# A two-layer graph network block on one core: two blocks of nodes summed in PSUM before each addition, and what moves with it

## The chip, the cores and the metric

One core of a Trainium2 chip runs the whole program. The metric is device time in microseconds (us) of one execution. Three runs of the kernel before took 1553.76, 1556.94 and 1557.53 us, median 1556.94.

## The reference, cut to what matters

```python
# x (3125, 256); src, dst (50000,), dst sorted, denser at low numbers; edge_weight (50000,)
h = segment_sum(edge_weight[:, None] * x[dst], src) @ W0.T + b0
x = layernorm(x + h)
x0 = out = x
for _ in range(5):
    agg = segment_sum(out[src], dst) / max(deg, 1)
    out = relu((0.1 * x0 + 0.9 * agg) @ W1)
return layernorm(x + out)
```

Nodes are handled in 25 blocks of 128 (NB = 25, the last half empty). Products run in fp16 as high and low halves.

## The kernel before, in words

**Weighted product.** First y = x W0^T is made for all blocks (high and low half, in SBUF). Then the adjacency is built as a dense matrix, window by window: a window is 16 destination nodes (WIN), 8 windows are one block d (WPB), 196 windows in all. A window takes one or more steps; a step handles two chunks of 128 edges (Q = 2). GpSimd picks the scalars of a chunk (L458); VectorE makes one-hot rows lo_rows and key_rows (L780, L782) and one scaled copy (L786); ScalarE makes three scaled copies (L556, L559); TensorE multiplies them, six matmuls of 400 columns a step (L1009, L1012, L1015), into PSUM: counts in one bank, weights in another, each pair of banks used by every other window. All further steps of a window share one set of rows (FURTHER). When a window is complete, ScalarE copies the high half of the weights to wadj (L569) and the counts to adj (L572), then makes its copies for the next window, in this order (block_windows of ScalarE calls copy_window, then weight_rows). VectorE makes the rows of the next window, then the low half of the weights of this one (L768), then adds a piece to h (L795).

A complete block of wadj (128 rows of 3200 columns, twice) is turned by 8 DMA transposes that SyncE issues (L351), into four slots wadjT. A piece is 3 or 4 node blocks (PIECES, 8 of them). TensorE multiplies one piece after each window (multiply_piece, L1035: three matmuls of 256 columns for a node block), two windows after the block is complete, into four PSUM banks of two node blocks each. VectorE adds each pair to h (add_piece, L795): 13 additions for each of the 25 blocks, 325 in all. There are two wadj tiles; ScalarE may write one again when SyncE says that its transposes have landed (wadj_free). The second wadj tile lies where blocks 0 and 1 of adj belong, so these two are written further on and go to DRAM and back (adj_scratch, L345 and L359). W1 is loaded on the same queue right after that return (L362), and ScalarE waits for it ahead of the first square root of the layernorm (L630, then L603).

The engines' programs are straight code for blocks 0 to 3, a hardware loop of five turns over four blocks each, then straight code for block 24 (4 windows). At the start of each block every engine loads the bounds of its windows into registers (load_block): four words, eight on GpSimd.

**Layernorm and first layer.** VectorE takes statistics by groups of five blocks (L826 on), ScalarE scales them (L608, L610), GpSimd makes the low half (L483), and TensorE begins to aggregate with each block as it comes, for the first two groups of columns together (L1110). x0 is turned (L1122) and copied (L618) between, through a ring of five. The degrees are summed by VectorE (L858), then TensorE (L1088, sum_degrees), then inverted (L868, L869).

**Layers.** Per layer, seven groups of 448 columns: 100 matmuls (L1110), mean and mixing on VectorE (L926, L928), the halves (ScalarE L655, VectorE L934), then the product with W1 (make_blocks, L1100), eight blocks into the next group's aggregation. In the last layer the result is added to h (L948) and normalized (layernorm: L826, L829, L831, ScalarE L603, L838 to L849) and stored.

```python
for k in range(n):                       # ScalarE, block_windows
    copy_window(place_, slot, k, pair, side, windows[k][0])
    weight_rows(pair + side, 1 - side, windows[k])
```

## Time and profile before

| | |
|---|---|
| profiled execution | 1556.3 us, its span 1554.4 us |
| median of three runs | 1556.94 us |
| TensorE busy | 1419.1 us (91%), 8448 matmuls |
| VectorE busy | 949.9 us (61%) |
| ScalarE busy | 612.7 us (39%) |
| GpSimd busy | 186.9 us (12%) |
| mean granted TensorE clock | 0.986 of full |

The spans of an engine's instructions are pipelined: a matmul is shown with 0.33 us though the next starts 0.17 us later, and "busy" is the union of such spans. So a start-to-start distance says what an instruction costs its engine, and a high busy share alone does not say that the engine is what others wait for.

### The profile page before, as it was taken

The numbers are of one execution on the slowest core, as the hardware profiler recorded it, in microseconds if no ns is written. First come the engines' busy times: TensorE is split into PE (matmuls) and PEld (weight loads), VectorE is DVE, ScalarE is ACT, GpSimd is POOL, SyncE is SP. The second block draws the span as 40 slices with busy tenths as digits, with TensorE's granted clock in tenths as the row PEclk, the third lists the DMA queues.
The fourth block names the chain that finished last, engine by engine and source line by source line (L and its number), as shares of the span: only waits on it lengthen the run. The fifth ranks groups of instructions, "written<-read, shape, count | busy, mean of one in ns | idle before, by whom it ended". The sixth has DMA issues, their size and how long they took to land.

```text
span 1554.4 us, 32013 instructions
## 1 busy us (share of the span) xinstructions
PE 1419.1 (91%) x8448; PEld 796.9 (51%) x8449; DVE 949.9 (61%) x2902; ACT 612.7 (39%) x1700; POOL 186.9 (12%) x729
## 2 busy tenths in 40 slices
PE   3777899999999989899888999999999999999996
PEld 2422455555555555555444555555555555555553
DVE  6566799999999989998836673221222221223344
ACT  1567777777777767676541011110111110110000
POOL 2422222222211111111210000000000000000000
PEclk9999999999999999999889999999999999999998
DMA  3000233333334344435230001101111101131003
GB/s 108 1 0 18 75 63 60 59 61 66 69 66 79 72 72 79 79 78 95 97 121 24 25 25 36 35 20 36 36 36 36 31 23 36 36 121 36 27 28 101
DMA packets 188828, 84.25 MB, mean 54 GB/s; under 512 B 161519, under 2 KB 187363, under 8 KB 188294
## 3 DMA queue, kind: packets, MB, share of 16 engines
q1 hardware_dynamic: 188678, 82.61, 22.6%
q8 instruction: 51, 0.84, 0.2%
q14 instruction: 99, 0.81, 0.2%
HBM read 31.85 MB, written 11.40 MB: 28 GB/s over the span
## 4 chain that ended last, share of the span: by engine, by line
PE 70%; DVE 11%; issue 8%; ACT 6%; ACTq 1%; DMA 1%; DVEq 1%; POOLq 0%; POOL 0%; SPq 0%
PE ps L1110 40%; PE ps L1012 6%; PE ps L1100 5%; PE ps L1015 5%; PE ps L1009 5%; PE ps L1035 5%; DVE h L795 3%; ACT lo_rows L556 2%; ACT wadj L569 2%; DVE lo_rows L780 1%; ACT adj L572 1%; DVE key_rows L782 1%; PE ps L502 1%; DVE lo_rows L786 1%; DVE inv L869 1%
## 5 line engine op out<-in xcount | busy, mean ns | idle before, releaser
L1110 PE MATMUL ps<-adj,xs 128*128 128x448 f16 x3500 | 680.3, 356 | 9.6 <-POOL xs L483 6.3
L1110 PEld LDWEIGHTS ps<-adj,xs 128*128 128x128 f16 x3500 | 345.0, 99 | 328.5 <-issue 17.3
L1035 PE MATMUL ps<-y,wadjT 128*128 (+2 forms) x1875 | 238.7, 273 | 11.9 <-DVE h L795 4.7
L1009 PE MATMUL ps<-key_rows,lo_rows 128*128 128x400 f16 x658 | 220.4, 335 | 29.7 <-DVE key_rows L782 19.9
L556 ACT ACTIVATE lo_rows<-lo_rows,scal 128x128 f16<-128x128 f16 x658 | 231.5, 398 | 29.1 <-DVE lo_rows L780 28.8
L1012 PE MATMUL ps<-key_rows,lo_rows 128*128 128x400 f16 x658 | 221.4, 336 | 22.8 <-ACT lo_rows L556 12.5
L926 DVE TENSOR_TENSOR mean<-ps,inv 128x448 f32<-128x448 f32 x70 | 43.7, 625 | 312.1 <-PE ps L1110 305.1
L655 ACT ACTIVATE hT<-x0T 128x448 f16<-128x448 f32 x70 | 40.4, 577 | 481.1 <-DVE x0T L928 481.1
L1015 PE MATMUL ps<-key_rows,lo_rows 128*128 128x400 f16 x658 | 219.8, 334 | 0.9
L1035 PEld LDWEIGHTS ps<-y,wadjT 128*128 128x128 f16 (+1 forms) x1875 | 174.1, 98 | 77.7 <-issue 27.1
L782 DVE TENSOR_SCALAR key_rows<-iota_key,scal 128x400 f16<-128x400 f16 x658 | 208.4, 317 | 0.2 <-issue 0.2
L795 DVE TENSOR_TENSOR h<-ps,h 128x512 f32<-128x512 f32 (+1 forms) x325 | 204.3, 660 | 5.8 <-PE ps L1035 5.8
L458 POOL TENSOR_TENSOR scal<-tab,win_key 128x4 f32 (+1 forms) x658 | 145.7, 224 | 513.4 <-ACT lo_rows L556 328.1
L780 DVE TENSOR_SCALAR lo_rows<-iota_lo,scal 128x128 f16<-128x128 f16 x658 | 163.2, 248 | 54.8 <-PE ps L1015 25.9
L569 ACT ACTIVATE wadj<-ps 128x400 f16<-128x400 f32 x196 | 98.8, 504 | 161.5 <-PE ps L1015 149.9
L559 ACT ACTIVATE lo_rows<-lo_rows,scal 128x128 f16<-128x128 f16 x329 | 129.4, 393 | 0.0
L1009 PEld LDWEIGHTS ps<-key_rows,lo_rows 128*128 128x128 f16 x658 | 64.1, 97 | 107.4 <-issue 50.6
L768 DVE TENSOR_TENSOR wadj<-ps,wadj 128x400 f16<-128x400 f32 x196 | 111.4, 568 | 12.6 <-ACT wadj L569 11.3
L1012 PEld LDWEIGHTS ps<-key_rows,lo_rows 128*128 128x128 f16 x658 | 64.1, 97 | 100.9 <-ACT lo_rows L556 71.3
L940 DVE SCALAR_TENSOR_TENSOR xs<-ps,xs 128x256 f16<-128x256 f32 x100 | 42.5, 425 | 108.4 <-ACT xs L659 108.4
L572 ACT ACTIVATE adj<-ps 128x400 f32 (+1 forms) x196 | 97.5, 498 | 0.0
L1100 PE MATMUL ps<-w1s,hT 128*128 128x256 f16 x750 | 90.2, 277 | 4.2 <-DVE hT L934 3.8
(125 smaller groups left out, 725.3 us busy)
## 6 DMA issues: line engine op xcount, KB each, us to landing
x0T<-x0T_scratch SPq DMA_DIRECT2D x35, 448.0 KB, 3.8
inv<-inv_scratch SPq DMA_DIRECT2D x28, 224.0 KB, 3.8
x_scratch<-h SPq DMA_DIRECT2D x5, 640.0 KB, 2.9
x0T_scratch<-x0T_ring SPq DMA_DIRECT2D x25, 128.0 KB, 2.2
h<-x_scratch SPq DMA_DIRECT2D x1, 3200.0 KB, 10.4
h<-in_x SPq DMA_DIRECT2D x1, 3072.0 KB
wadjT<-wadj SPq DMA_TRANSPOSE x192, 2.7
adj_scratch<-adj SPq DMA_DIRECT2D x1, 1600.0 KB, 5.7
```

What stands on the lines that cost most here:

```text
L458: nc.gpsimd.tensor_tensor(out=scal[:, s, q, :], in0=tab[:, chunk + q, :], in1=win_key[:, w, :], op=ALU.subtract).then_inc(scal_ready[s][q], 1)
L556: nc.scalar.activation(rows[:, q, 1, :], rows[:, q, 0, :], ACT.Copy, scale=scal[:, s, q, 2:3]).then_inc(wh_made[s][q], 1)
L569: nc.scalar.activation(wadj[slot][:, :, 0, bass.ds(column, WIN)], ps[:, WGT + side, 0:NB * WIN].rearrange("p (b j) -> p b j", j=WIN), ACT. ...
L780: nc.vector.tensor_scalar(rows[:, q, 0, :], iota_lo[:], scal[:, s, q, 1:2], None, ALU.is_equal).then_inc(lo_made[s][q], 1)
L782: nc.vector.tensor_scalar(key_rows[s][:, q], iota_key[:], scal[:, s, q, 0:1], None, ALU.is_equal).then_inc(key_made[s][q], 1)
L795: nc.vector.tensor_tensor(out=h[:, 2 * q:2 * q + n, :], in0=ps[:, L0B + q % 4, 0:n * D].rearrange("p (b c) -> p b c", c=D), in1=h[:, 2 * q ...
L1009: nc.tensor.matmul(ps[:, CNT + side, 0:NB * WIN], lo_rows[s][:, q, 0, :], keys, start=first, stop=True, skip_group_check=True)
L1012: nc.tensor.matmul(ps[:, WGT + side, 0:NB * WIN], lo_rows[s][:, q, 1, :], keys, start=first, stop=True, skip_group_check=True)
L1015: nc.tensor.matmul(ps[:, WGT + side, 0:NB * WIN], lo_rows[s][:, q, 2, :], keys, start=False, stop=True, skip_group_check=True).then_inc(ro ...
L1035: last = nc.tensor.matmul(to, wadjT[p % SLOTS][0:rows, b - PIECES[p][0], a, :], y[0:rows, d * 2 + c, :], start=(n == 0), stop=(n == 2))
L1100: last = nc.tensor.matmul(ps[:, ZL + b % NZL, 0:D], hT[:, k, a, at_:at_ + P], w1s[:, k, c, :], start=(n == 0), stop=(n == 3 * KC - 1))
L1110: last = nc.tensor.matmul(ps[:, AGG + n % 2 * 2 + k, 0:GW], xs[:, layer % 2, b, c, k * P:(k + 1) * P], adj[:, g * GH:(g + 1) * GH, b, :], ...
```

## The change

- Blocks are taken in twos. The products of both blocks of a pair with a node pair are summed in the same PSUM bank (start only at the first matmul of the bank, group check off) and VectorE adds once: 13 additions for each of 12 pairs and 13 for the last single block, 169 in all. A window is followed by one part: one piece of one of the two blocks. The matmuls stay 1875.
- wadj has four tiles. Three of them lie in the place of blocks 0 to 5 of adj, so six blocks (4800 KB) go to DRAM at block 6 and come back at the end.
- Registers: one word (two on GpSimd) is loaded for each two windows, where it is needed.
- Layernorm: statistics and scaling of a group follow each other; ScalarE scales all 25 blocks and only then copies x0 (turns begin after block 12, not 8). The degrees of groups 2 to 6 are summed two blocks into the next group. The first load of x0T is issued as soon as its blocks are stored.
- Last group of the last layer: aggregated one half of the features after the other, W1's product too, block 24 in a bank of its own, and each block's statistics follow its addition.

The diff, cut:

```diff
-    AWAY = 19
+    AWAY, NAWAY, NWADJ = 15, 6, 4
+    NTWO = NB // 2
+    def multiplied(two, p, i):
+        return two * 2 * NB + 2 * PIECES[p][0] + (i + 1) * len(PIECES[p])
@@ registers
-        eng.load(regs[1:1 + n * WPB // 2], ...)            # once a block
+    def block_bounds(eng, regs, d, n):
+        end = halves(eng, regs[WORDS - 1], MOST)[1]
+        for k in range(0, n, 2):
+            ends = halves(eng, regs[k // 2], MOST)
+            ...
+            yield end, ends[0], first[0]
+            yield ends[0], ends[1], first[1]
+            end = ends[1]
+            if k + 2 < n:
+                load_word(eng, regs, d, k // 2 + 1)
+            elif n == WPB:
+                load_word(eng, regs, d + 1, 0)
@@ SyncE
-            for d in range(NB - 1):
-                sp.wait_ge(wgt_copied, count(wgt_copied, (d + 1) * WPB))
+            for two in range(NTWO):
+                sp.wait_ge(wgt_copied, count(wgt_copied, (two + 1) * 2 * WPB))
+                if two == NAWAY // 2 - 1:
+                    sp.wait_ge(cnt_copied, count(cnt_copied, NAWAY * WPB))
+                    sp.dma_start(adj_dram, adj[:, 2 * AWAY:2 * (AWAY + NAWAY)]...).then_inc(adj_spilled, 16)
+                for j in range(2 * WPB):
+                    p, i = j // 2, j % 2
+                    ...
+                    sp.dma_start_transpose(wadjT[j % SLOTS]..., wadj[(two * 2 + i) % NWADJ]...)
+            for b in range(NB):
+                store_x0T(b)
+                if b == GW // P + XR:
+                    load_x0T(0, 0)
@@ ScalarE
-            for n in range(NB // G):
-                scale_blocks(n)
-                ...
-                copy_x0(x0_copies(n))
+                scale_blocks(range(n * G, n * G + 2))
+                if n + 1 < NB // G:
+                    deviation(n + 2, G)
+                scale_blocks(range(n * G + 2, (n + 1) * G))
+            copy_x0(range(NB))
@@ VectorE
-                    if k >= 3 and before >= 1:
-                        add_piece(d - 1, k - 3)
-                    elif k < 3 and before >= 2:
-                        add_piece(d - 2, k + 5)
+                    step = second * WPB + k
+                    ahead = 1 if step >= 4 else 2
+                    if step % 2 == 0 and (not isinstance(two, int) or two >= ahead):
+                        add_piece(two - ahead, (step - 4) // 2 % WPB)
...
+                add_piece(NTWO, p)
+                if p == 4:
+                    group_statistics(0)
+                elif p == 5:
+                    scale_group(0)
...
+                        if n == LAYERS * NG - 1:
+                            low_half(k)
...
+                            if g == NG - 1:
+                                last = nc.vector.bn_stats(stat[:, b - blocks[0], :], h[:, b, :])
@@ TensorE
-                    if k >= 2 and before >= 1:
-                        multiply_piece(d - 1, k - 2)
-                    elif k < 2 and before >= 2:
-                        multiply_piece(d - 2, k + 6)
+                    step = second * WPB + k
+                    ahead = 1 if step >= 2 else 2
+                    if not isinstance(two, int) or two >= ahead:
+                        part = (step - 2) % (2 * WPB)
+                        multiply_piece(two - ahead, part // 2, part % 2)
...
-            LAG, APART = 8, 3
+            LAG, APART = 12, 3
...
-                        if layer == 0 and b == NB - 2:
-                            sum_degrees(g)
-                        if b == 8:
+                        if 3 <= n <= NG and b == 2:
+                            sum_degrees(n - 1)
+                        if b == (14 if 3 <= n <= NG else 8):
...
+            for k in range(KC):
+                for b in range(NB):
+                    ...
+                    aggregate(layer, b, (g,), (k,))
+            for k in range(KC):
+                pe.wait_ge(mean_lo, 2 * (layer * NG + g) + k + 1)
+                for b, at_ in last_blocks:
+                    ...
+                    last = make_half(b, at_, k)
```

## Rows read from the trace of the kernel before

**Rows 1.** Busy time by stage; columns: stretch, length, engines, PE clock, DMA, GB/s

```profile
core 0: us, PE busy (x) PEld busy (x) DVE busy (x) ACT busy (x) POOL busy (x), PEclk, DMA share, GB/s
92.10:727.90 635.80, 579.04 (x3621) 322.24 (x3621) 578.83 (x2067) 455.08 (x1334) 139.88 (x628) 1.00 0.34 65
...
756.40:819.40 63.00, 52.12 (x256) 28.50 (x256) 35.93 (x86) 32.17 (x76) 16.30 (x24) 0.87 0.34 112
819.40:851.20 31.80, 28.23 (x149) 15.45 (x150) 18.04 (x28) 4.42 (x10) 0.00 (x0) 0.89 0.11 29
851.20:1534.10 682.90, 682.45 (x3894) 380.43 (x3892) 230.07 (x459) 73.88 (x163) 0.00 (x0) 1.00 0.13 41
```

**Rows 2.** The page's costliest groups: the additions to h

```profile
L795 DVE TENSOR_TENSOR h<-ps,h 128x512 f32<-128x512 f32 (+1 forms) x325 | 204.3, 660 | 5.8 <-PE ps L1035 5.8
```

**Rows 3.** Timeline of windows with one step; start, length, engine, line, count, [idle before]

```profile
656.74 12.88 SPq L351 DMA_TRANSPOSE wadjT<-wadj  x6
...
657.59 0.50 ACT L569 ACTIVATE wadj<-ps 128x400 f16<-128x400 f32 x1 [1.00 <-PE ps L1015]
...
662.35 0.50 ACT L569 ACTIVATE wadj<-ps 128x400 f16<-128x400 f32 x1 [0.61 <-PE ps L1015]
...
663.13 0.69 ACT L556 ACTIVATE lo_rows<-lo_rows,scal 128x128 f16<-128x128 f16 x2
...
663.59 0.34 PE L1012 MATMUL ps<-key_rows,lo_rows 128*128 128x400 f16 x1
...
664.73 0.50 ACT L569 ACTIVATE wadj<-ps 128x400 f16<-128x400 f32 x1 [0.61 <-PE ps L1015]
664.87 1.51 PE L1035 MATMUL ps<-y,wadjT 128*128 x12 [0.27 <-DVE h L795]
...
667.52 0.51 ACT L569 ACTIVATE wadj<-ps 128x400 f16<-128x400 f32 x1 [1.03 <-PE ps L1015]
```

**Rows 4.** Timeline of one window with two steps

```profile
290.09 0.50 ACT L569 ACTIVATE wadj<-ps 128x400 f16<-128x400 f32 x1 [0.91 <-PE ps L1015]
...
293.54 0.50 ACT L569 ACTIVATE wadj<-ps 128x400 f16<-128x400 f32 x1 [0.81 <-PE ps L1015]
```

**Rows 5.** Line L569, all its instructions: shortest, median, longest ns, first and last start

```profile
L569 ACT ACTIVATE wadj<-ps x196: 504/504/506, 92.1 to 725.6; 128x400 f16<-128x400 f32 x196
```

**Rows 6.** DMAs issued from 187 to 189.3 us: count, size, us to landing

```profile
adj_scratch<-adj SPq DMA_DIRECT2D x1, 1600.0 KB, 5.7
wadjT<-wadj SPq DMA_TRANSPOSE x1, 6.6
```

**Rows 7.** The page's DMA issues

```profile
h<-x_scratch SPq DMA_DIRECT2D x1, 3200.0 KB, 10.4
...
adj<-adj_scratch SPq DMA_DIRECT2D x1, 1600.0 KB, 6.9
...
w_raw<-in_L_gnn_W SPq DMA_DIRECT2D x1, 256.0 KB, 7.2
```

**Rows 8.** Line L351, SyncE's transposes: ns of the issue (shortest, median, longest)

```profile
L351 SPq DMA_TRANSPOSE wadjT<-wadj x192: 1209/1212/2902, 150.3 to 731.7; - x192
```

**Rows 9.** Timeline, from the last products to the first aggregation

```profile
745.50 0.62 ACT L630 ACTIVATE w1s<-w_raw 128x512 f16<-128x512 f32 x1
746.13 1.28 ACT L603 ACT_TABLE_LOAD   x1
...
754.18 0.17 DVE L881 SCALAR_TENSOR_TENSOR shift<-mean_var,rstd 128x5 f32<-128x5 f32 x1
...
756.43 16.60 PE L1110 MATMUL ps<-adj,xs 128*128 128x448 f16 x72 [6.26 <-POOL xs L483]
```

**Rows 10.** Timeline, two waits of TensorE in the first layer

```profile
819.44 7.91 PE L1110 MATMUL ps<-adj,xs 128*128 128x448 f16 x32 [3.31 <-DVE x0T L928]
...
846.82 0.55 PE L1088 MATMUL ps<-halves_sum,ones_layers 128*128 128x448 f16 x2 [3.53 <-DVE halves_sum L858]
```

**Rows 11.** Timeline, the end of the program

```profile
1537.93 5.30 PE L1100 MATMUL ps<-w1s,hT 128*128 128x256 f16 x24 [3.75 <-DVE hT L934]
...
1545.16 0.38 DVE L829 BATCH_NORM_AGGREGATE mean_var<-stat 128x2 f32<-128x6 f32 x4
```

More of the change, by code:

```diff
@@ L79, in gnn_resnorm_kernel @@
     Y_IN = NB - 3
-    y_start = adj_end - Y_IN * YBLOCK
+    y_start = adj_end - Y_IN * YBLOCK - P * 4
     y, y_end = place("y", (P, 2 * NB, D), F16, y_start)
-    for d in range(2, NB):
-        assert d - 2 >= Y_IN or y_start + (d - 2) * YBLOCK >= adj_start + (d + 1) * BLOCK
-    AWAY = 19
-    assert adj_start + (AWAY + 2) * BLOCK <= y_start
+    for d in range(4, NB):
+        end = adj_start + (d + 1) * BLOCK - (BLOCK // 2 if d == NB - 1 else 0)
+        assert y_start + (d - d % 2 - 4) * YBLOCK >= end - (BLOCK if d % 2 == 1 else 0)
+        assert y_start + (d - d % 2 - 2) * YBLOCK >= end
+    AWAY, NAWAY, NWADJ = 15, 6, 4
+    assert adj_start + (AWAY + NAWAY) * BLOCK <= y_start and NAWAY == 2 * (NWADJ - 1)
     NWU = -(-N // WIN)
@@ L105, in gnn_resnorm_kernel @@
     wadj0, o = place("wadj0", (P, NB, 2, P), F16, y_end)
-    wadj1, wadj1_end = place("wadj1", (P, NB, 2, P), F16, adj_start)
-    assert wadj1_end <= adj_start + 2 * BLOCK
-    wadj = [wadj0, wadj1]
+    wadj, end = [wadj0], adj_start
+    for i in range(1, NWADJ):
+        t, end = place(f"wadj{i}", (P, NB, 2, P), F16, end)
+        wadj.append(t)
+    assert end <= adj_start + NAWAY * BLOCK
     lo_rows = [place("lo_rows0", (P, Q, 3, P), F16, o)]
@@ L273, in gnn_resnorm_kernel, with window_registers @@
     MOST = NWP * NCH // Q
-    def window_registers(eng, name):
-        return [eng.alloc_register(f"{name}{i}") for i in range(1 + WPB)]
+    WORDS = WPB // 2
+    def window_registers(eng, name, chunks=False):
+        return [eng.alloc_register(f"{name}{i}") for i in range((2 if chunks else 1) * WORDS)]
     def halves(eng, word, most):
@@ L465, in block_windows @@
             def block_windows(d, n):
-                windows = load_block(pool, regs, d, True)
-                for k in range(n):
-                    window_scalars(d * WPB + k + 1, d * (WPB // 2) + (k + 1) // 2, 1 - k % 2, windows[k])
+                for k, window in enumerate(block_bounds(pool, regs, d, n)):
+                    window_scalars(d * WPB + k + 1, d * (WPB // 2) + (k + 1) // 2, 1 - k % 2, window)
             with pool.Fori(0, NB - 1) as d:
@@ L789, in onehot_steps, with add_piece @@
                 all_steps(dve, pair, side, window, one_step)
-            def add_piece(d, p):
+            def add_piece(two, p):
                 for q in PAIRS[p]:
                     n = min(2, NB - 2 * q)
-                    dve.wait_ge(l0_done, count(l0_done, d * NB + 2 * q + n))
+                    last = 2 * q + n - 1
+                    done = (multiplied(two, p, 0) + last + 1 - PIECES[p][0] if not isinstance(two, int) or two < NTWO else
+                            (NB - 1) * NB + last + 1)
+                    dve.wait_ge(l0_done, count(l0_done, done))
                     nc.vector.tensor_tensor(out=h[:, 2 * q:2 * q + n, :],
@@ L827, in statistics @@
                 link(last)
+            def statistics(blocks, n):
+                w = len(blocks)
                 for j, b in enumerate(blocks):
@@ L1089, in sum_degrees, with make_half @@
                 last.then_inc(deg_summed, 1)
+            def make_half(b, at_, k):
+                for n, (a, c) in enumerate(((0, 0), (0, 1), (1, 0))):
+                    last = nc.tensor.matmul(ps[:, z_bank(b), 0:D], hT[:, k, a, at_:at_ + P], w1s[:, k, c, :],
+                                            start=(k == 0 and n == 0), stop=(k == KC - 1 and n == 2), skip_group_check=True)
+                return last
             def make_blocks(layer, g):
@@ L1096, in make_blocks, with aggregate @@
                         pe.wait_ge(out_added, b + 1 - NZL)
-                    n = 0
                     for k in range(KC):
-                        for a, c in ((0, 0), (0, 1), (1, 0)):
-                            last = nc.tensor.matmul(ps[:, ZL + b % NZL, 0:D], hT[:, k, a, at_:at_ + P], w1s[:, k, c, :],
-                                                    start=(n == 0), stop=(n == 3 * KC - 1))
-                            n += 1
+                        last = make_half(b, at_, k)
                     last.then_inc(out_done, 1)
-            def aggregate(layer, b, groups):
-                for k in range(KC):
+            def aggregate(layer, b, groups, halves=range(KC)):
+                for k in halves:
                     for c in range(2):
```

277 lines of the change are left out of this document (148 added, 129 removed).

## The prediction

> **What bounds the kernel now.** The times by stage come first. The window stage takes 635.8 us, with TensorE and VectorE both shown 91% busy [rows 1]. From 756.4 to 851.2 us, the start of the layers, TensorE's clock is 0.87 and 0.89; after that, to 1534.1, it is busy 682.45 of 682.90 us at full clock [rows 1]. So the layers proper are full and can give nothing; time can come from the windows, from the joint between the two parts, and from the end.
>
> In the window stage I read start-to-start distances. In a window with one step ScalarE starts its copy of the weights at 662.35 and again at 664.73: 2.38 us [rows 3]. The distance closes over four things. Two copies take ScalarE to 663.13 (0.78); its first scaled copy for the next window lets TensorE start L1012 at 663.59 (0.46); the rest of that window's matmuls and a semaphore lead to the next copy at 664.73 (1.14) [rows 3]. ScalarE had waited 0.61 us for TensorE, so neither is full, yet together they are a ring, and VectorE's additions and TensorE's pieces are not in it. With two steps the same ring takes 3.45 us (290.09 to 293.54) [rows 4]. Most of the 196 windows [rows 5] after block 3 sit at 2.38, or at 3.45 to 3.6. Adding up what each start-to-start distance of L569 has above these two, from block 2 on, gives about 27 us: some 10 where the hardware loop turns, 17 elsewhere. That 17 is all that a shorter VectorE can reach while the ring stands, and the change leaves the ring as it is: same copies, same order.
>
> **The change, part by part.**
>
> *Half the additions.* 325 become 169; 156 times 0.66 us is 103 us of VectorE busy time [rows 2]. I cost it at almost nothing: the ring hides it. If the ring were not what bounds, up to that much would come back (first rival). What it does reach: where a piece of 12 matmuls follows, TensorE waits 0.27 us for an addition and the next distance is 2.79 instead of 2.38 [rows 3]. That is 0.41 us about once a block; now it comes once in two blocks, with a second 12-matmul part beside it that costs perhaps 0.1. 22 x 0.41 less 11 x 0.51 is **3 us** gained. Small delays in windows of two steps (3.5 to 3.6 for 3.45) should shrink too: **2 us** by guess, between 0 and 9 (the remainder of the 17).
>
> *Register loads.* At a block's start ScalarE's idle time is 1.00 us instead of 0.61 [rows 3]: four words and their unpacking make it 0.39 late. Now one word comes each two windows. The trace shows no one-word load. From below, it fits in the 0.61 us that ScalarE waits anyway, and the 0.39 vanishes (22 x 0.39 is 8.6 gained); from above, it costs the 0.39 that four words cost, 92 times, 36 us, less the 8.6. I take the lower end, since a quarter of the work meets a slack larger than the whole excess, and count **5 us**, as TensorE's and VectorE's loads are not seen apart.
> The Trainium skill has rules on either side. "DMA: Bandwidth & Descriptors" (Latency and other measured facts) gives a register load from memory a floor of about 600 ns: by that, splitting one load into four multiplies the cost, and the sum would go to the slower rival below. "Runtime: NRT & Kernel Launch" (Instruction fetch mechanics) has about 200 ns for each register, by which a word costs a quarter and stays hidden. No row here parts the two.
>
> *Waiting for two blocks.* Block 1 is now without pieces, 75 matmuls fewer; they filled gaps of the ring, so nothing is gained there. They turn up behind the last window, where nothing hides them: below.
>
> *4800 KB to DRAM instead of 1600.* The transposes are queued behind: the first one after the old spill landed after 6.6 us, the spill after 5.7 [rows 6], so it follows 1.3 us behind (0.4 us later issue). For the size I use the slope of the loads, 10.4 less 6.9 us for 1600 KB more [rows 7]: 5.7 + 7.0 is 12.7 us; thrice the old time, 17.1, is the upper bound. From the transposes' issue (656.74) to the first piece (664.87) is 8.1 us [rows 3]; with two steps in each of three windows (3.45 for 2.38) 11.3. TensorE then waits, with all windows behind it: 12.7 + 1.3 - 0.4 - 11.3, some 2.3 us, up to 6.7; I take **3 us lost**.
> Windows in all: 3 + 2 + 5 - 3 = 7 us gained.
>
> *The tail.* After the last window there were 63 matmuls of whole blocks, now 138 (46 node blocks). At 0.11 us (a piece of 12 takes 1.51, one of 9 some 0.36 less, 0.12) that is 8 us more. SyncE issues a transpose in 1.21 us [rows 8], longer than a part of 9 takes, so the last ten parts go at 1.25: another 1.5 us. Then the return of adj: 4800 KB, 6.9 + 7.0 = 13.9 us (upper bound 20.7) [rows 7], and W1 behind it, as now (7.2 behind 6.9) [rows 7]. ScalarE needs W1 before the first square root. Counted from the last window's end (727.9): last transposes landed +16.8, return issued +17.2, W1 there +31.4. Then the copy and the table load (0.62 and 1.28) [rows 9], root and scales 1.3, and as before 2.25 us from L881 to L1110 (754.18 to 756.43) [rows 9]: first aggregation at +36.9. It was at 756.43, +28.5. **8.4 us lost**; if W1 came in time, about 4; with the return at 20.7 us, 15.
>
> *Start of the layers.* From 756.4 to 851.2 TensorE did 304 aggregating matmuls, 42 of W1, 50 turns and 9 for degrees; at full-clock prices (0.19, 0.117, 0.11, 0.19) 70 us of work in 94.8. 25 are lost in waits and at the lower clock (0.87 and 0.89 of 2.4 GHz, stretches at 1.2) [rows 1]. The change takes out the wait for x0T (3.31 us at 819.44) and for the degrees (3.53 at 846.82) [rows 10], each followed by matmuls at 1.2 GHz, and the alternation of scaling and copying on ScalarE, which made TensorE stop twice for about 4 us. It leaves: the first 3 us at low clock; a wait at block 12, when the third turn needs a copy that ScalarE makes only after all 25 blocks (25 x 1.0 us plus a wait of 2.5 for the second group, so about 3.5 us, and 1.6 of low clock after it); short waits between three turns in a row, 3; and 2 for the inverse of the second group's degrees. 13 of 25 remain: **12 us gained**, between 6 and 18.
>
> *Layers.* Same work, full engine: 0.
>
> *The end.* The last products began at 1537.93, 3.75 us after the last aggregation, took 5.30 us at 1.2 GHz, and the aggregate statistics came at 1545.16 [rows 11]. Now half of the products is done in the wait, the second features' mean and halves take 2.7, and each block costs 0.9 for addition and statistics: 1534.1 + 2.8 + 0.5 + 3.6 = 1541.0. **4.2 us gained**.
>
> **Sum:** 7 - 8.4 + 12 + 4.2 = 14.8. Against the profiled execution, 1556.3 us (0.6 below the median), this is 1541.5; I say 1541.
>
> **The rivals.**
> 1. *VectorE is the bound.* For it: 91% busy, as TensorE. Then half the additions give until TensorE's own work is the limit: some 508 of 636 us at 0.167 and 0.107 a matmul. Halfway there, 70 us: 1475. Against it: the ring closes to 0.01 us and distances are equal after one and after two additions. Chance 0.06.
> 2. *Slower: the loads aren't hidden.* ScalarE, in the ring, loads a word ahead of every second window; if each adds its cost to the ring, 92 times, the gain of 5 is gone and the change breaks even at 9.8 / 92 = 0.11 us a load; at 0.16 it is slower by a measurable amount. At 0.39 [rows 3] it is 36 - 10, so 1582. For it: a four-word load was seen late; the fixed part of a load may be most of it. Chance 0.10. The first of the two pages above is this rival's rule.
> 3. *The joint takes back what the layers' start gives.* The spill and return at their upper bounds (7 and 15 lost), windows 7 for the rest, layers' start 12, end 4: 1555, no change to be told. It needs DRAM transfers that don't gain from size; against it the 3200 KB load at 10.4 us. Chance 0.12.
> My forecast has 0.72, with some 0.02 of it too small to tell.
>
> **Numbers.** A measurement can tell about 0.3%, 4.7 us, from none. Faster: forecast 0.70, rival 1, and 0.02 of rival 3: 0.78. Same: 0.02 and 0.08: 0.10. Slower: rival 2 and 0.02 of rival 3: 0.12. The range reaches down by the rest of the windows' 17 us and the upper bound of the layers' start (1523), up to rival 3 and the near end of rival 2 (1558); it leaves out rival 1 and most of rival 2.
>
> **What would show it.** Right: 169 additions, and L569 still at 2.38 and 3.45 from start to start; ScalarE's idle before it at a block's start near 0.61; one stop of TensorE in block 6 behind the spill; L630 waiting for W1's DMA; the first aggregation some 37 us behind the last window; one wait of 3 to 4 us at the third turn of x0; 1541 for L829. Wrong: distances below 2.3 us (rival 1), or every second window longer by a fixed amount with "issue" ahead of it (rival 2), or two stops of 7 us and more at the spill and at the return (rival 3).

## The result, and the profile after

The changed kernel is slower: 1561.37 us (median of 10 runs, 1559.02 to 1565.19) against 1554.82 (10 runs, 1552.61 to 1557.53), a ratio of 1.0041 with a 95% interval of 1.0029 to 1.0053. The forecast was 1541, 14 us faster; 1561 is outside its range. The profiled execution took 1562.54 us, its span 1560.8.

Dividing both spans at the same four events shows where it went. "Windows" runs from the first to the last copy of weights by ScalarE, "joint" from there to the first aggregation, "layers" to the last aggregation, "end" to the end of the span.

| us | start | windows | joint | layers | end | span |
|---|---|---|---|---|---|---|
| before | 92.1 | 633.5 | 30.9 | 777.7 | 20.3 | 1554.4 |
| after | 93.1 | 646.1 | 42.6 | 763.3 | 15.7 | 1560.8 |
| after less before | +1.0 | +12.6 | +11.7 | -14.4 | -4.6 | +6.4 |
| forecast | 0 | -7 | +8.4 | -12 | -4.2 | -14.8 |

Three of four stages moved as forecast, within 3.3 us. The windows miss by 20 us. The page of the changed kernel has these two lines. The first gives packets, MB and share of queue q8; the second is the group of the additions:

```profile
q8 instruction: 87, 1.43, 0.4%
...
L847 DVE TENSOR_TENSOR h<-ps,h 128x512 f32<-128x512 f32 (+1 forms) x169 | 106.6, 661 | 16.7 <-PE ps L1108 16.7
```

The additions are 169, and 98 us of VectorE are gone against [rows 2]. The ring stands all the same. Here is the changed kernel's timeline of ScalarE in windows with one step (start, length, [idle before]):

```profile
684.75 0.50 ACT L610 ACTIVATE wadj<-ps 128x400 f16<-128x400 f32 x1 [0.62 <-PE ps L1084]
...
687.13 0.50 ACT L610 ACTIVATE wadj<-ps 128x400 f16<-128x400 f32 x1 [0.62 <-PE ps L1084]
...
689.51 0.50 ACT L610 ACTIVATE wadj<-ps 128x400 f16<-128x400 f32 x1 [0.62 <-PE ps L1084]
```

2.38 us each time, as in [rows 3], although VectorE now adds once or twice in every second window and not at all in those between. The line of q8 is the new thing. The page before has there:

```profile
q8 instruction: 51, 0.84, 0.2%
```

36 more packets of 16 KB (1.43 MB / 87) of code. It is TensorE's code: the built program before has 13,170 instructions of TensorE, 51.4 times 256, and the queue carries 51 packets. Counted from 200 to 735 us, where the loop runs, the queue has 12 packets before and 46 after; these are the lines of the DMA view, of the kernel before and of the changed one:

```profile
q8 instruction: 12, 0.20, 0.2%
```

```profile
q8 instruction: 46, 0.75, 0.6%
```

Narrowed to the turns, from 350 to 724 us, the same view of the kernel before has no line for q8 at all, and that of the changed kernel holds all 36:

```profile
q8 instruction: 36, 0.59, 0.7%
```

And this is TensorE's timeline of the changed kernel where its hardware loop turns for the first time, from the last piece of block 7 to the first windows of block 8:

```profile
362.50 1.15 PE L1108 MATMUL ps<-y,wadjT 128*128 x9
368.30 0.34 PE L1078 MATMUL ps<-key_rows,lo_rows 128*128 128x400 f16 x1 [4.66 <-issue]
368.48 0.46 PE L1081 MATMUL ps<-key_rows,lo_rows 128*128 128x400 f16 x1
368.73 0.54 PE L1084 MATMUL ps<-key_rows,lo_rows 128*128 128x400 f16 x1
...
371.73 0.46 PE L1084 MATMUL ps<-key_rows,lo_rows 128*128 128x400 f16 x1
```

TensorE waits 4.66 us for nothing that the profile shows ("issue"), and then its matmuls take 0.54 us for 0.33. The view by stretch tells why, in its clock column; stretches: the stop, what follows it, the time after:

```profile
362.50:368.30 5.80, 1.15 (x10) 0.79 (x9) 4.39 (x18) 2.63 (x8) 1.25 (x6) 1.00 0.85 86
368.30:372.00 3.70, 3.70 (x12) 1.72 (x13) 0.24 (x2) 0.00 (x0) 0.00 (x0) 0.54 0.02 4
372.00:380.00 8.00, 7.66 (x54) 4.79 (x53) 7.10 (x29) 6.36 (x20) 1.62 (x7) 1.00 0.27 53
```

The granted clock is 0.54 in the 3.7 us behind the stop: near 1.2 of 2.4 GHz. At the same place the kernel before waits once, for ScalarE, and goes on at full clock. Its timeline of TensorE there:

```profile
358.53 1.15 PE L1035 MATMUL ps<-y,wadjT 128*128 x9
360.89 0.34 PE L1009 MATMUL ps<-key_rows,lo_rows 128*128 128x400 f16 x1 [1.21 <-ACT adj L572]
361.23 0.34 PE L1012 MATMUL ps<-key_rows,lo_rows 128*128 128x400 f16 x1
361.45 0.34 PE L1015 MATMUL ps<-key_rows,lo_rows 128*128 128x400 f16 x1
```

ScalarE's copies give the price. Adding, for each of the four jumps back of the loop, the distances of the last window of a turn and the first two of the next gives 43.9 us before and 59.6 after: 15.7 us more, where the windows came out 19.6 above the forecast. TensorE's waits from 100 to 735 us, grouped, changed kernel (total, times, longest):

```profile
PE ps L1078 <- issue: 21.6, 13, 5.4
PE ps L1081 <- ACT lo_rows L597: 14.4, 22, 1.0
PE ps L1078 <- DVE key_rows L831: 7.8, 30, 0.6
PE ps L1108 <- DMA wadjT<-wadj: 3.1, 1, 3.1
```

and the line of the kernel before that answers to the first:

```profile
PE ps L1009 <- issue: 2.7, 11, 0.4
```

The fourth of these waits is the spill's stop in block 6. Its timeline: the first piece behind the 4800 KB, and its 12 matmuls at low clock (2.74 us for 1.47):

```profile
314.18 0.33 PE L1084 MATMUL ps<-key_rows,lo_rows 128*128 128x400 f16 x1
317.62 2.74 PE L1108 MATMUL ps<-y,wadjT 128*128 x12 [3.11 <-DMA wadjT<-wadj]
```

The joint of the changed kernel, in its timeline: the two DMAs, W1's copy, the table, the first aggregation:

```profile
760.79 0.34 SPq L395 DMA_DIRECT2D adj<-adj_scratch  x1
761.17 0.43 SPq L398 DMA_DIRECT2D w_raw<-in_L_gnn_W  x1
...
776.42 0.63 ACT L679 ACTIVATE w1s<-w_raw 128x512 f16<-128x512 f32 x1 [6.34 <-DMA w_raw<-in_L_gnn_W]
777.07 1.28 ACT L652 ACT_TABLE_LOAD   x1
...
779.62 0.17 DVE L938 SCALAR_TENSOR_TENSOR shift<-mean_var,rstd 128x5 f32<-128x5 f32 x1
...
781.87 8.30 PE L1186 MATMUL ps<-adj,xs 128*128 128x448 f16 x35 [7.21 <-POOL xs L524]
```

Its first layer, TensorE's timeline: the third turn of x0 and the wait for x0T:

```profile
807.91 0.41 PE L1198 MATMUL ps<-identf,h 128*128 128x128 f32 x2 [4.26 <-ACT x0T_ring L666]
...
837.95 2.25 PE L1186 MATMUL ps<-adj,xs 128*128 128x448 f16 x11 [1.69 <-DVE x0T L991]
```

And its end, the last products and the last statistics:

```profile
1544.97 1.47 PE L1167 MATMUL ps<-w1s,hT 128*128 128x256 f16 x12
1547.78 1.49 PE L1167 MATMUL ps<-w1s,hT 128*128 128x256 f16 x12 [1.34 <-DVE hT L980]
...
1551.59 0.38 DVE L882 BATCH_NORM_AGGREGATE mean_var<-stat 128x2 f32<-128x6 f32 x4
```

ScalarE waits 6.34 us for W1, which lies behind the 4800 KB; the wait for x0T shrank from 3.31 [rows 10] to 1.69; the last products are 12 at a time at full clock instead of 24 in 5.30 us [rows 11].

### The profile page after: what moved, and what is told of

It is laid out like the page before. It is cut to its first block, busy times and chain, and to the rows that moved or that the text cites. A ratio compares the mean times of both kernels' runs of the same rounds, so it can differ in the third digit from the quotient of the medians.

```text
span 1560.8 us, 32378 instructions
## 1 busy us (share of the span) xinstructions
PE 1419.4 (91%) x8448; PEld 795.4 (51%) x8449; DVE 875.0 (56%) x2746; ACT 611.7 (39%) x1700; POOL 187.2 (12%) x729
## 3 DMA queue, kind: packets, MB, share of 16 engines
q8 instruction: 87, 1.43, 0.4%
## 4 chain that ended last, share of the span: by engine, by line
PE 75%; issue 6%; DVE 6%; ACT 6%; DMA 3%; ACTq 1%; DVEq 0%; POOLq 0%; POOL 0%; SPq 0%
PE ps L1186 40%; PE ps L1108 8%; PE ps L1081 7%; PE ps L1084 6%; PE ps L1078 6%; PE ps L1167 5%; DMA wadjT<-wadj 2%; ACT lo_rows L597 2%; ACT adj L613 1%; DMA w_raw<-in_L_gnn_W 1%; ACT wadj L610 1%; PE ps L543 1%; DVE h L847 1%; DVE key_rows L831 1%; ACT xs L656 1%
## 5 line engine op out<-in xcount | busy, mean ns | idle before, releaser
L1186 PE MATMUL ps<-adj,xs 128*128 128x448 f16 x3500 | 673.3, 354 | 8.9 <-POOL xs L524 7.2
L1078 PE MATMUL ps<-key_rows,lo_rows 128*128 128x400 f16 x658 | 223.1, 339 | 40.8 <-issue 21.7
L1081 PE MATMUL ps<-key_rows,lo_rows 128*128 128x400 f16 x658 | 224.1, 341 | 23.4 <-ACT lo_rows L597 15.4
L1084 PE MATMUL ps<-key_rows,lo_rows 128*128 128x400 f16 x658 | 222.1, 337 | 1.0
L1078 PEld LDWEIGHTS ps<-key_rows,lo_rows 128*128 128x128 f16 x658 | 64.6, 98 | 124.4 <-issue 72.5
L847 DVE TENSOR_TENSOR h<-ps,h 128x512 f32<-128x512 f32 (+1 forms) x169 | 106.6, 661 | 16.7 <-PE ps L1108 16.7
L1081 PEld LDWEIGHTS ps<-key_rows,lo_rows 128*128 128x128 f16 x658 | 64.6, 98 | 100.5 <-ACT lo_rows L597 68.9
L1084 PEld LDWEIGHTS ps<-key_rows,lo_rows 128*128 128x128 f16 x658 | 64.8, 99 | 53.1 <-DVE lo_rows L835 11.1
## 6 DMA issues: line engine op xcount, KB each, us to landing
adj_scratch<-adj SPq DMA_DIRECT2D x1, 4800.0 KB, 14.9
```

What stands on the lines that cost most here:

```text
L847: nc.vector.tensor_tensor(out=h[:, 2 * q:2 * q + n, :], in0=ps[:, L0B + q % 4, 0:n * D].rearrange("p (b c) -> p b c", c=D), in1=h[:, 2 * q ...
L1078: nc.tensor.matmul(ps[:, CNT + side, 0:NB * WIN], lo_rows[s][:, q, 0, :], keys, start=first, stop=True, skip_group_check=True)
L1081: nc.tensor.matmul(ps[:, WGT + side, 0:NB * WIN], lo_rows[s][:, q, 1, :], keys, start=first, stop=True, skip_group_check=True)
L1084: nc.tensor.matmul(ps[:, WGT + side, 0:NB * WIN], lo_rows[s][:, q, 2, :], keys, start=False, stop=True, skip_group_check=True).then_inc(ro ...
L1186: last = nc.tensor.matmul(ps[:, AGG + n % 2 * 2 + k, 0:GW], xs[:, layer % 2, b, c, k * P:(k + 1) * P], adj[:, g * GH:(g + 1) * GH, b, :], ...
```

## The experiments

**What could make the loop's turn dear?** The built programs say where TensorE's loop lies. I count instructions from the program's start (a matmul counts two, its weight load and itself). The body has 1813 instructions before and 1812 after. It didn't grow, but it begins at instruction 2055 before (7 modulo 256) and at 1916 after (124 modulo 256), since the code ahead of it shrank. (The expectations below give the body as 1791, 1790 and, with the new loads, 1810. That count stopped at the start of the loop's last piece of straight code, 22 to 24 instructions too early: it is 1813, 1812 and 1834, and where they say how far the body reaches into the eighth block, 22 to 24 are missing. The starts are right.) Theory A: the body's place on blocks of 256 instructions, 16 KB, decides whether it is still at hand when the loop turns. Rival L: the register loads, 16 a turn instead of 4, make TensorE late. Rival S: the spill and what follows from it.

**First batch: moving the loop by executed instructions.** In TensorE's program, long before the loop (140 and 64 in the changed kernel, 118 in the kernel before):

```diff
+            for _ in range(140):
+                pe.sem_inc(pe_pad, 1)
             pe.wait_ge(edges_split, 1)
```

> The changed kernel with 140 semaphore increments put into TensorE's program long before its hardware loop, where it waits for the edges anyway; nothing else differs. They move the loop's first instruction from 124 to 7 modulo 256, where the kernel before has it. Theory A (the pages of the loop's code): the loop's body of 1790 instructions is fetched again in each turn since it lies otherwise on the 16 KB blocks in which code is fetched; then the four stops of 4 to 5 us at the turns go, q8 returns to some 50 instruction packets from 87, the joints (windows 0 and 1 of blocks 8, 12, 16, 20) return to some 8 us from 11 to 13, and the time is some 16 us less: 1545. Rival L (register loads, 16 a turn in place of 4, make TensorE late at the turn): nothing moves, 1561. Rival S (the longer spill and return alone): nothing moves either.

1562.77 us (4 runs), ratio to before 1.0053 (1.0033 to 1.0072): the time didn't move, where theory A expected 1545. But q8 fell to 51 packets, and the windows took 629.3 us (110.7 to 740.0) instead of 646.1: 16.8 less. The increments themselves had pushed the first window from 93.1 to 110.7, 17.6 us, and that hid it. The total alone would have killed the right theory.

> As the run before, with 64 increments in place of 140: the loop begins at 187 modulo 256 and its body touches 8 blocks of 256 instructions, as at 124 (at 7 it touches 8 as well, the last one barely: 7 + 1790 is 1797, five instructions into the eighth). Theory A in its simple form (what counts is where in a block the body begins and ends): the turns stay slow at this offset, 1561, with some 87 packets of q8. If the turns are fast here too, it isn't the offset but the loop's distance from something else. Rivals L and S: 1561 with both offsets.

1563.84 us (2 runs), ratio 1.0068 (1.0044 to 1.0093), q8 87, windows 644.1: slow turns at 187 as at 124.

> The kernel before with 118 such increments, which put its loop at 124 modulo 256, where the changed kernel has it. Theory A: the four turns are now slow in the kernel before as well: q8 rises from 51 packets to some 87, stops of 4 to 5 us at each turn appear, and the time rises by 10 to 16 us, to some 1568. Rivals L and S: 1555, as before.

1586.80 us (4 runs), ratio 1.0214 (1.0197 to 1.0232). q8 87 packets, windows 650.6 instead of 633.5, first window 13.7 us later. The kernel before, with no register load changed and the small spill, gets the slow turns: this speaks against L and S.

**The ring, by itself.** In ScalarE's program of the kernel before:

```diff
-                    copy_window(place_, slot, k, pair, side, windows[k][0])
                     weight_rows(pair + side, 1 - side, windows[k])
+                    copy_window(place_, slot, k, pair, side, windows[k][0])
```

> The kernel before with ScalarE's scaled rows for window w+1 put ahead of its copies of window w's products, so the ring of my prediction (ScalarE copies, then scales, then TensorE multiplies, then ScalarE copies) is open; VectorE's 325 additions are unchanged. If the ring sets 2.38 us a window, distances of one-step windows fall to what the next engine needs, VectorE or TensorE with 91% each: 2.2 to 2.3, some 10 to 20 us less in all, 1540. If VectorE is already the bound (rival 1 of the prediction), distances stay at 2.38 and the time at 1555.

1686.19 us, ratio 1.0861 (1.0843 to 1.0879): a plain miss. The distances of one-step windows are now mostly 3.47 and 2.88 in turn. The timelines of ScalarE and VectorE in that run show how they close:

```profile
668.99 0.48 ACT L569 ACTIVATE wadj<-ps 128x400 f16<-128x400 f32 x1
...
671.47 0.80 ACT L556 ACTIVATE lo_rows<-lo_rows,scal 128x128 f16<-128x128 f16 x2 [1.61 <-DVE lo_rows L780]
```

```profile
669.51 0.57 DVE L768 TENSOR_TENSOR wadj<-ps,wadj 128x400 f16<-128x400 f32 x1 [0.75 <-ACT wadj L569]
670.00 1.28 DVE L795 TENSOR_TENSOR h<-ps,h 128x512 f32<-128x512 f32 x2
671.19 0.25 DVE L780 TENSOR_SCALAR lo_rows<-iota_lo,scal 128x128 f16<-128x128 f16 x1
```

VectorE takes the rest of the weights only after ScalarE's copy, then its additions, then the rows that ScalarE's scaling needs, and the copy is now behind that scaling. The swap didn't open a ring, it closed one through VectorE, and in this one the additions count: two make 3.47, one makes 2.88. So the order of ScalarE's work, and not how busy an engine is, decides which operations are in the ring. That the original ring is what sets 2.38 is supported by this and by 2.38 staying with half the additions; it isn't shown, since a kernel with the ring truly open wasn't made.

**Second batch: moving the loop at no cost.** A branch over instructions that never run, just ahead of TensorE's first window:

```diff
-            window_products(0, 0, 0, load_first(pe, regs))
+            first_window = load_first(pe, regs)
+            with pe.If(first_window[0] > NCHP):
+                for _ in range(137):
+                    pe.sem_inc(pe_pad, 1)
+            window_products(0, 0, 0, first_window)
```

> The changed kernel with 137 instructions that are never executed (a branch over them) ahead of TensorE's first window, so that its loop begins at 7 modulo 256 as in the kernel before. The increments of the earlier runs were executed: they brought the loop to that place too, but delayed the first window by some 14 to 17 us, which hid what they gave. Theory A: windows (first to last copy of weights) 629 us as with the executed increments, not 646; q8 with some 50 packets; the time 1545, some 16 below the changed kernel and 0.6% below the kernel before. Rival L (register loads): 646 and 1561. If branching over the padding costs a fetch of its own, 1 to 5 us of the gain go there.

1542.86 us (4 runs, 1541.77 to 1543.77), ratio to before 0.9930 (0.9903 to 0.9958). Windows 627.0, q8 51. The distances at the four jumps back add up to 40.9 us instead of 59.6. From 353 to 718 us q8 has no packet. Its stages, windows, joint, layers and end:

```profile
92.60:719.60 627.00, 573.60 (x3530) 312.85 (x3530) 496.10 (x1902) 452.36 (x1330) 138.36 (x627) 1.00 0.34 68
719.60:762.20 42.60, 31.11 (x281) 23.88 (x279) 21.13 (x49) 12.44 (x20) 0.67 (x1) 0.94 0.67 183
762.20:1525.30 763.10, 756.29 (x4299) 422.45 (x4300) 293.00 (x588) 111.07 (x251) 18.41 (x24) 0.99 0.15 47
1525.30:1541.00 15.70, 2.83 (x25) 2.06 (x22) 7.74 (x25) 0.78 (x2) 0.00 (x0) 0.72 0.09 29
```

TensorE's clock in the windows is 1.00 again, and the last three stages are those of the changed kernel to within 0.2 us. So the whole difference, 19 us, sits in the windows and comes with the loop's place.

> The kernel before with 115 unexecuted instructions, which put its loop at 124 modulo 256, the place that it has in the changed kernel. Theory A: windows 650 us instead of 633, q8 some 87 packets, time 1555 + 17 = 1572. The executed increments gave 1587, of which some 14 should be the delay of the start. If the start isn't what cost these 14, it is 1587 again.

1573.04 us (4 runs), ratio 1.0136 (1.0103 to 1.0168); windows 652.7, q8 87. Its timeline at the first turn has the same stop:

```profile
364.95 0.51 PE L1009 MATMUL ps<-key_rows,lo_rows 128*128 128x400 f16 x1 [5.43 <-issue]
```

Given and taken away by nothing but unexecuted code: theory A holds in both directions.

> As the first run, and three edits on SyncE: the spill of six places of adj goes in three transfers of 1600 KB, each when its two blocks are counted, instead of one of 4800 KB; W1's load is issued ahead of adj's return; and two of the six places of adj come back one pair of blocks earlier. Expected beside the first run: the stop of 2.3 to 4.6 us in block 6 vanishes (copies there 3.5 apart); the copy of W1 no longer ends TensorE's tail (it waited 6 us for it), so the first aggregation comes 5 to 8 us sooner behind the last window. In sum 8 to 12 us below the first run: 1535. If the transfers cost the same in parts as whole (contention with the transposes), only the part of W1 is left, 5 us: 1540.

```diff
-                if two == NAWAY // 2 - 1:
+                if two < NAWAY // 2:
...
+                if two == NTWO - 2:
+                    sp.wait_ge(adj_spilled, 48)
+                    sp.dma_start(adj[:, 0:4]..., adj_dram[:, 0:4 * NB * HALF]).then_inc(adj_back, 16)
...
-            sp.dma_start(adj[:, 0:2 * NAWAY]..., adj_dram).then_inc(adj_back, 16)
             sp.wait_ge(tab_used, 1)
             sp.dma_start(w1, ...).then_inc(w1_in, 16)
+            sp.dma_start(adj[:, 4:2 * NAWAY]..., adj_dram[:, 4 * NB * HALF:]).then_inc(adj_back, 16)
```

1537.63 us (4 runs), ratio 0.9901 (0.9871 to 0.9931), 16 us below the kernel before in the same batch and the fastest here. Beside the first run of this batch it is 5.2 us, not the 8 to 12 expected: block 6 takes 28.1 us instead of 32.1 (a copy each 3.4 to 3.6; the stop is gone), as expected, but the joint takes 39.7 instead of 42.7, 3 us less for the 5 to 8 expected.

> The kernel before with the changed kernel's register loads alone (one word each two windows, in every engine, in place of four or eight at a block's start), and 226 unexecuted instructions, so that TensorE's loop, 19 instructions longer by the loads, begins at 0 modulo 256. The prediction counted 5 us gained; its rival up to 26 lost (0.39 for each of 92 loads, less 9). The distances of the runs so far (2.51 at most block starts in both kernels, not the 2.77 that I took) say nearly nothing: 1553 to 1556, windows 632 to 635. If q8 shows more than 51 packets, the loop at its length of 1810 no longer stays, and the time is 10 to 17 us higher for that reason.

1576.86 us (4 runs), ratio 1.0158 (1.0127 to 1.0188), q8 88, windows 657.4: slow turns again, so it says nothing of the loads. I had brought the loop to 0 in the belief that a block begins there.

**Third batch: loads, end, and the edge of the block.** The kernel before with the changed kernel's `block_bounds` and `load_word` in place of its `load_block`, on three engines, TensorE's program untouched:

> The kernel before with the one-word loads on ScalarE, VectorE and GpSimd, and TensorE's program unchanged (its loop at 7 modulo 256, 1791 instructions). The run with the loads on all four engines showed 88 packets of q8 and slow turns, since TensorE's body had grown to 1810 instructions, so it said nothing of the loads themselves. Here q8 should be 51. My prediction's term: 5 us gained by the loads. Its slower rival: up to 26 lost. What the traces since suggest (block starts 2.51 with and without): windows within 2 us of 633, time within 3 us of 1554.

1552.10 us (10 runs), ratio 0.9978 (0.9964 to 0.9992), windows 631.9, q8 51. A small gain, 1.6 us in the windows of the profile.

> The changed kernel with the 137 unexecuted instructions, and the end as in the kernel before: the last group's two halves of features summed block by block and multiplied only when both low halves are there. Prediction's step for the end: 4.2 us gained, so this one is 4 to 5 us slower than the run without this edit (1543): 1547. If the end's gain came from the clock or from something else, no difference.

The edit puts the old loop over blocks and groups back in place of the last two, with the low halves made after both means. 1547.88 us (4 runs), ratio 0.9954 (0.9937 to 0.9970), against 0.9930 (0.9903 to 0.9958) without the edit: by the ratios 3.7 us slower, but the two intervals overlap. In its profiled execution, the fastest of the four, the end is 18.3 us instead of 15.7: 2.6, where 4.2 were counted. The rest hangs on the granted clock. In the kernel before, the last 24 products took 5.30 us at low clock [rows 11]; in the run of the kernel before with unexecuted instructions they ran at full clock, in this line:

```profile
1556.63 2.79 PE L1104 MATMUL ps<-w1s,hT 128*128 128x256 f16 x24 [3.76 <-DVE hT L934]
```

and its end is 17.7 us instead of 20.3. So the new end gives 2.0 to 4.6 us, as the low clock misses or meets the old end's products.

Two more places of the loop, 130 and 145 unexecuted instructions:

> As the run with 137 unexecuted instructions, with 130: TensorE's loop of 1790 begins at 0 modulo 256 and ends 254 into its seventh block. If the code must lie in at most seven blocks of 256 counted from the program's start, with some slack at the end (the loop at 7 reaches 5 into the eighth and was quick, one at 0 with 1810 reached 18 and was slow), this is quick: q8 51 packets, 1543. If the blocks are counted from another place, so that 7 was the exact fit, it is slow: q8 87, 1560.

1562.80 us (one run), windows 647.0, q8 73. Slow at 0. By the full count this body too reaches 20 instructions into an eighth block, so the run didn't try seven blocks against eight; it shows that a start of 0 is slow where 7 is quick. The packets are fewer than at 124: the first two turns have nine each, the last two only three together, yet TensorE stops 3.9 and 4.5 us there too.

> The same with 145: the loop begins at 15 modulo 256 and reaches 13 instructions into the eighth block. With blocks counted so that 7 is an exact fit, it is slow: q8 87, 1560. With a slack of more than 13 instructions at the end it is quick: q8 51, 1543.

1547.23 us (one run), windows 628.7, q8 51. Quick at 15.

**Fourth batch: what was left open.**

> The kernel before with one-word loads on all four engines, its TensorE loop of 1810 instructions begun at 15 modulo 256, where the loop of 1790 was quick (it reached 13 instructions into the eighth block; this one reaches 33). If the place of the start decides, q8 is 51 and the time says what TensorE's own loads cost: with the loads on the other three engines it was 1552.1, so 1549 to 1555 if TensorE's are hidden as well, and some 10 us more (22 blocks at 0.4) if rival L holds for TensorE alone. If the length decides, q8 is 70 to 90 and the time 1570 to 1577 as with this loop at 0.

1552.37 us (10 runs), ratio 0.9980 (0.9966 to 0.9993), q8 52, windows 628.1 in the profiled execution, which at 1546.63 us was the fastest of the ten. With TensorE's loads too, the time is that of the three engines' loads; the rival of the prediction is dead, and the body of 1834 is quick from 15. So its growth was not what made it slow at 0, as I had written ahead of the run on three engines.

> The changed kernel with 194 unexecuted instructions: the loop of 1790 begins at 64 modulo 256 and reaches 62 into the eighth block, between 15 (quick) and 124 (slow). If only a short end in the eighth block is allowed (10 or 20 instructions), q8 87 and 1561; if up to a quarter of a block, q8 51 and 1545. No theory of mine says which.

1542.09 us (one run), windows 626.9, q8 51: quick, though the body reaches 84 instructions into the eighth block.

The two single edits of SyncE's program:

```diff
+            sp.wait_ge(tab_used, 1)
+            sp.dma_start(w1, ...).then_inc(w1_in, 16)
             sp.wait_ge(adj_spilled, 16)
             sp.dma_start(adj[:, 0:2 * NAWAY]..., adj_dram).then_inc(adj_back, 16)
...
             for b in range(NB):
                 store_x0T(b)
-                if b == GW // P + XR:
-                    load_x0T(0, 0)
+            load_x0T(0, 0)
```

> The changed kernel with 137 unexecuted instructions and W1's load issued ahead of adj's return. In the run without this edit ScalarE waited 6.2 us for W1's data (landed 15.3 us after its issue, behind 4800 KB). Theory: the first root is then made when VectorE's statistics are there, as in the run with all three edits on SyncE, and the first aggregation comes 39 to 40 us behind the last window instead of 42.7: 3 us, 1540. If 4800 KB of adj in one piece end the tail instead (return some 2 us later), nothing: 1543.

1541.95 us (4 runs), ratio 0.9907 (0.9887 to 0.9927). Against 0.9930 (0.9903 to 0.9958) this can't be told apart in the timed runs; the profile shows it. The joint is 39.7 us instead of 42.7: W1 alone is worth 3.0 there, all that the three edits together gave the joint. ScalarE no longer waits for W1; it waits for VectorE's statistics.

> The changed kernel with 137 unexecuted instructions and SyncE's load of the first group of x0T behind all stores, as in the kernel before. The prediction counted the wait at that place (3.3 us, and 1.2 GHz after it) as part of the 12 us gained at the start of the layers. Expected 3 to 5 us slower than without the edit: 1547. If the load was hidden anyway, 1543.

1548.47 us (4 runs), ratio 0.9956 (0.9940 to 0.9973), against 0.9930: some 4 us, with intervals that overlap a little. In the profile TensorE's wait for x0T is 3.20 instead of 1.69, the 32 aggregations behind it take 7.88 us instead of 6.23, and the layers 766.4 instead of 763.1.

The placements together (start modulo 256, length, packets of q8, us of windows; the two left out, with executed code, agree: 629.3 at 7 and 650.6 at 124). The rows at 0 with 1812, at 15 with 1812 and at 64 are one run each:

| kernel | start | length | q8 | windows |
|---|---|---|---|---|
| changed, unexecuted code | 0 | 1812 | 73 | 647.0 |
| before, loads | 0 | 1834 | 88 | 657.4 |
| **before** | 7 | 1813 | 51 | 633.5 |
| changed, unexecuted code | 7 | 1812 | 51 | 627.0 |
| changed, unexecuted code | 15 | 1812 | 51 | 628.7 |
| before, loads | 15 | 1834 | 52 | 628.1 |
| changed, unexecuted code | 64 | 1812 | 51 | 626.9 |
| **changed** | 124 | 1812 | 87 | 646.1 |
| before, unexecuted code | 124 | 1813 | 87 | 652.7 |
| changed, executed code | 187 | 1812 | 87 | 644.1 |

## Why the prediction was wrong

**The step that failed** is the one that set "some 10 where the hardware loop turns" aside as given. The forecast took the ring and the loop's turns as they were and changed only what the diff changes. A turn has a price of its own, which hangs on where TensorE's code begins, and the diff moved that by 139 instructions. It cost 19 us (646.1 against 627.0), more than the whole gain that was forecast. That it was the place and nothing else in the diff is shown by the runs in which only unexecuted code was added, in either kernel.

**Windows, the rest: the sum right, the terms not all.** With the loop back at 7, they take 627.0 (625.6 to 629.3 in the seven profiled executions with quick turns): 6.5 gained, forecast 7. But 3.0 of the 6.5 lie in the windows at the loop's jumps back, for which the forecast had nothing. Elsewhere windows of one step gave 4.4, where 3 were counted for the piece waits: in the middle of every second one-step block the distance is now 2.38 instead of 2.6 to 2.8, as forecast. Windows of more steps gave 0.6 and blocks 0 and 1 0.9, together 1.5 for the guess of 2. The other block starts gave 1.4, and these are what the 5 us for the register loads stood for: "ScalarE's idle near 0.61 at a block's start" was wrong. It is 0.74 in the changed kernel, with distances of 2.50 or 2.51, and the kernel before has 2.51 to 2.57 at most of the same places. My 1.00 [rows 3] was one of three long ones among eleven such places, so 22 x 0.39 was far too much. In timed runs the kernel before with the new loads alone is at 0.9980, 3 us faster: they cost nothing, and more than 3 us can't be laid to them. So this sum came near the forecast in part by luck.

**The spill: mechanism right, size by the forecast and somewhat above.** It landed after 14.9 us in this profile and one other and after 13.9 in eight, where I took 12.7. TensorE then waited 3.1 and some 2.3 us, and a stretch at low clock came behind it. Block 6 takes 30.4 to 34.1 us with the large spill and 28.1 to 28.4 without: 2 to 6 us for 3. The return took 15.0 us, nearer to the slope of the loads (13.9) than to proportion (20.7).

**The joint: 11.7 for 8.4.** The return was issued 19.1 us behind the last window's end (forecast 17.2), as the last pair's transposes are late, and W1's copy began 15.6 us later (14.2). Together these are the 3.3 us above the forecast. That W1 ends the chain was right; the price of its place in the queue is 3.0 in the profile, where the prediction had about 4 (8.4 less 4).

**Layers' start: 14.4 for 12**, and the wait for x0T, taken alone, 3.3 of it. The wait of "3 to 4 at the third turn" came as 4.26. **End: 4.6 for 4.2**, but only 2.6 in the profile when undone. Both numbers hang on the one profile of the kernel before: in the three profiled runs of it with a branch over unexecuted code (two of them with the new loads) the layers take 775.9 to 776.2 us instead of 777.7 and the end 17.7 instead of 20.3, because stretches at low clock fall elsewhere. By those, the layers gave 12.6 and the end 2.0.

**The rivals.** VectorE as bound fell: with 98 us less work on it, 2.38 stays. The loads fell: 0.9980 with all of them. The third rival (the joint takes back the layers' gain) came in part: the joint lost 11.7 of its 15 and the spill 2 to 6 of its 7. (Its sum has a slip, too: without the spill the windows' gain is 10, not 7, so by its own terms the time is 1552.) None of the three, and no chance of mine, was for what happened. I had weighed what two pages state on register loads ("Runtime: NRT & Kernel Launch", Instruction fetch mechanics, and "DMA: Bandwidth & Descriptors", Latency and other measured facts, both of the Trainium skill), and they bear on the wrong thing. The Trainium skill's "Runtime: NRT & Kernel Launch" tells, in the same section, that TensorE's instruction memory is a first-in-first-out store of 128 KB, 2048 instructions, filled in blocks of 256. As an estimate from that figure, a body of 1812 fits with 236 to spare, and only if it touches no more than eight blocks: an alignment rival stood on a page that I cited. The same section of the Trainium skill has a taken branch whose target is outside the current two pages force a fetch. The trace contradicts this for TensorE's loop: in the kernel before it jumps back over 1813 instructions, with no packet of q8 from 350 to 724 us and waits for issue of at most 0.5 us.

Put together, the changes gave 11 us in timed runs (1542.9 against 1553.9, 13.4 between the two profiled spans) when the loop lies well, where 14.8 were forecast.

## What to carry to other kernels

When TensorE's code contains a long hardware loop, look at the loop's turns ahead of any sum: an "issue" wait of 4 to 5 us there with low clock behind it, or more packets on the queue that loads 16 KB of code, says that the body is fetched anew each turn. The packets are the surer sign: in four of the six kernels with slow turns the profile puts two of the four stops down to VectorE's copy of the weights instead of "issue". Any edit of the code ahead of it, even one that removes work, can switch this on or off. Compare kernels with the loop at the same place, and pad with unexecuted code, since executed padding can cost as much as it brings. Compare stage by stage too: the total of the first padding run hid 17 us against 18.

## What the runs showed of the hardware

- A loop body of 1812 to 1834 TensorE instructions is kept over four jumps back when it begins at 7, 15 or 64 modulo 256 (no packet of q8 after its first turn), and fetched again at 0, 124 and 187: some 9 packets of 16 KB a turn at 124 and 187 (87 against 51 in four), fewer at 0 with 1812 (73), a stop of up to 5.4 and 5.8 us, then a few us at low clock (3.7 at 0.54). Price for four turns: 15 to 20 us of windows, 29 for the body of 1834.
- The start and not the length decides among these: 1834 is quick from 15 and slow from 0. All placements fit this: blocks begin between 1 and 7 behind my count, eight are held, and the next one is asked for when the run is somewhere between about 80 and 140 into a block. That is a reading of these placements, not a thing seen: which code a packet holds the trace doesn't say, and between 64 and 124, and between 187 and 256, nothing was run. It doesn't explain why at 0 the last two turns fetched so little and stopped all the same.
- 140 executed semaphore increments on TensorE delayed the first window by 17.6 us, 118 by 13.7 and 64 by 4.9: 0.08 to 0.13 us each, although TensorE waits there for its next data.
- A DMA of 4800 KB of DRAM traffic landed after 13.9 to 15.4 us, and 256 KB queued behind it after 14.8 to 15.5, against 2.8 and 3.0 when it went first.
